# Attention q/k loads with 16 outer rows instead of 3, and softmax sums inverted once per batch as 128x64, in a hybrid attention/expert layer

**Profile.** How to read it: one execution, slowest core, us unless ns; L and a number is a source line. 1 busy time by engine, 2 the same in 40 slices (tenths; PEclk the granted TensorE clock), 3 DMA queues, 4 the chain that set the end, 5 groups by cost and what they waited for, 6 DMA issues and landing times. The chain is left out here.

```text
span 2013.0 us, 31666 instructions
## 1 busy us (share of the span) xinstructions
PE 1493.7 (74%) x10596; PEld 1077.7 (54%) x10596; DVE 1091.9 (54%) x1899; ACT 781.1 (39%) x1279; POOL 265.7 (13%) x316
## 2 busy tenths in 40 slices
PE   6847766676667777667667644469998899978999
PEld 5734433343335544334334323357887777756887
DVE  6645544444428755344445438875656566645444
ACT  3204433443441224344344341125555344424554
POOL 3000100100102201010010013330000222211000
PEclk8867877777888858677777776769999899988999
DMA  8952222222225532222222223100000000000000
GB/s 291 354 215 93 90 87 95 91 83 92 90 75 184 197 107 100 87 89 80 92 91 82 89 82 105 62 21 0 1 0 0 4 1 0 0 1 11 22 21 32
DMA packets 65505, 161.97 MB, mean 80 GB/s; under 512 B 6432, under 2 KB 16288, under 8 KB 64160
## 3 DMA queue, kind: packets, MB, share of 16 engines
q1 hardware_dynamic: 55200, 127.58, 17.4%
q0 software_dynamic: 10240, 33.56, 5.1%
HBM read 93.49 MB, written 67.11 MB: 80 GB/s over the span
## 5 line engine op out<-in xcount | busy, mean ns | idle before, releaser
L677 DVE TENSOR_REDUCE attn_block_max<-bank 128x4 f32<-128x512 f32 x640 | 414.2, 683 | 366.8 <-PE bank L732 361.6
L651 ACT ACTIVATE attn_probs<-bank 128x512 f32<-128x512 f32 x640 | 355.2, 597 | 561.3 <-PE bank L732 558.4
L752 PE MATMUL bank<-q,k 49*128 49x512 f32 (+3 forms) x1024 | 343.1, 416 | 278.0 <-DMA q<-attn_shift_rows 187.8
L739 PE MATMUL bank<-k,q 48*128 48x512 f32 (+3 forms) x1024 | 367.5, 448 | 22.2 <-PEq L275 16.0
L1324 PE MATMUL bank<-xt_sb,ffn_w 128*128 128x512 f32 (+1 forms) x1536 | 372.4, 403 | 5.1 <-POOL ffn_w L1208 5.1
L752 PEld LDWEIGHTS bank<-q,k 49*128 49x128 f32 x1024 | 189.5, 219 | 343.7 <-DMA q<-attn_shift_rows 151.4
L1324 PEld LDWEIGHTS bank<-xt_sb,ffn_w 128*128 128x128 f32 x1536 | 292.2, 192 | 75.3 <-POOL ffn_w L1208 5.3
L1268 DVE TENSOR_TENSOR ffn_acc<-ffn_acc,ffn_relu 128x512 f32<-128x512 f32 x224 | 154.2, 691 | 178.7 <-ACT ffn_relu L1230 178.7
L1230 ACT ACTIVATE ffn_relu<-bank,ffn_bias_e,ffn_share 128x512 f32<-128x512 f32 x224 | 174.3, 778 | 151.3 <-PE bank L1324 151.3
L732 PE MATMUL bank<-later,pick 64*128 64x128 bf16 (+2 forms) x1280 | 224.4, 264 | 0.0
L732 PE MATMUL bank<-earlier,pick 64*128 64x128 bf16 (+2 forms) x1280 | 217.2, 258 | 0.0
(11 more groups left out here) (146 smaller groups left out, 1707.8 us busy)
## 6 DMA issues: line engine op xcount, KB each, us to landing
k<-k_parts SPq DMA_DIRECT2D x128, 192.0 KB
q<-q_parts SPq DMA_DIRECT2D x128, 192.0 KB
attn_v<-v_ones POOLq DMA_DIRECT2D x64, 256.0 KB, 7.2
weighed<-attn_raw POOLq DMA_DIRECT2D x64, 256.0 KB, 6.2
q_parts<-qkv_out_parts SPq DMA_DIRECT2D x16, 512.0 KB, 4.8
k_parts<-qkv_out_parts SPq DMA_DIRECT2D x16, 512.0 KB, 4.1
v_ones<-qkv_v SPq DMA_DIRECT2D x8, 1024.0 KB, 7.0
q_parts<-conv_out_parts SPq DMA_DIRECT2D x16, 512.0 KB, 3.2
```

Source lines behind the costliest of these rows:

```text
L651: act.activation(probs[r % 2][:, u, :], exp_bank[bank_of(u)][:, :], ACT.Exp, scale=SCALE).then_inc(s_exp_read, 1)
L677: dve.tensor_reduce(out, blocks, AX.X, ALU.max).then_inc(s_max_read, 1)
L739: pe.matmul(max_bank[bank_of(u)][:, c:c + w], q[r][at:at + ROWS, h, qt * P:(qt + 1) * P], k[r][at:at + ROWS, h, 0:w], start=(c == 0), stop ...
L752: pe.matmul(exp_bank[bank_of(u)][:, c:c + w], k[r][at:at + ROWS + 1, h, kt * P:(kt + 1) * P], q[r][at:at + ROWS + 1, h, kt * P:S], start=( ...
```

**Old kernel.**

- time, median of 3 runs (lowest to highest): 2022.04 us (2016.47 to 2028.52)
- the profiled execution: time, span: 2014.66 us, 2013.0 us
- busy in the span: TensorE, VectorE, ScalarE, GpSimd: 1493.7, 1091.9, 781.1, 265.7 us
- mean granted TensorE clock: 0.824
- first attention, TensorE active from about / until about: 147 / 590 us
- convolution, until about: 707 us
- second attention, until about: 1190 us
- projection with the second layer norm, until about: 1350 us
- q and k loads: number, size: 256, 192 KB each

**Computes.**

```python
def _L0_attn_a_ref(x, Wqkv_w, Wqkv_b, conv_w, conv_b, out_w, out_b):
    b, s, d = x.shape
    qkv = (x @ Wqkv_w.T + Wqkv_b).reshape(b, s, 3, NUM_HEADS, HEAD_DIM)
    q, k, v = (qkv[:, :, 0], qkv[:, :, 1], qkv[:, :, 2])
    ctx = _causal_attn(q, k, v)            # softmax(q k^T / 4, causal) v
    ctx_c = ctx.reshape(b, s, d).transpose(0, 2, 1)
    conv_out = conv1d(ctx_c, conv_w, padding=1) + conv_b[None, :, None]
    q2 = conv_out.transpose(0, 2, 1).reshape(b, s, NUM_HEADS, HEAD_DIM)
    ctx2 = _causal_attn(q2, k, v)
    return ctx2.reshape(b, s, d) @ out_w.T + out_b

x = x + attn_a(layernorm(x));  x = x + ffn(layernorm(x))
x = x + attn_b(layernorm(x));  x = x + ffn(layernorm(x))
```

**Change tried.** Two things change. In the loads of q and k the DRAM rows are given in the order (d, part), so that the outer dimension has 16 entries and the next has 3, where it had 3 and then 16; the rows reach the buffers in the new order in both q and k. The softmax sums of a sequence are read back as one 128x64 tile (without the 16 repeats), inverted and stored to a DRAM tensor while the attention works on the next sequence; the sums of the last sequence are inverted at the start of the stage that follows. The convolution and the projection read the inverses, repeated over 16 partitions by the DMA, and no longer invert on VectorE.

```diff
+        self.inverse = nc.dram_tensor("inverse", [B, P, H * S // P], F32, kind="Internal").ap()
...
+BY_BATCH = (RING + 2, 5)
...
+def sums_of(weighed, b):
+
+    return weighed[bass.ds(NG * b, NG), :, 1, 0].rearrange("g h (n t) -> (g h) n t", t=H * S // P)
...
                 rows = src[:, first + i * ROWS_OUT:first + (i + 1) * ROWS_OUT, :]
                 sp.dma_start(dst[r][TILE * i:TILE * i + ROWS, :, :].rearrange("c h t -> c (h t)").bitcast(F32),
-                             rows.rearrange("s (d h) t -> s d (h t)", h=PER_TILE)).then_inc(self.s_loaded[r], 16)
+                             rows.rearrange("s (d h) t -> d s (h t)", h=PER_TILE)).then_inc(self.s_loaded[r], 16)
...
+        def ends_batch(i, r, after):
+
+            return r == after and not (isinstance(i, int) and i < RING)
...
+                    if ends_batch(i, r, 1):
+                        for s in s_weighed:
+                            pool.wait_ge(s, 16 * 2 * turn)
+                        if not (isinstance(turn, int) and turn == 1):
+                            pool.wait_ge(s_inverse_out, 16 * (turn - 1))
+                        pool.dma_start(sums[:, :], sums_of(sh.weighed, turn - 1)).then_inc(s_sums, 16)
+                    if ends_batch(i, r, 3):
+                        pool.wait_ge(s_inverse, turn)
+                        pool.dma_start(sh.inverse[turn - 1], sums[:, :]).then_inc(s_inverse_out, 16)
+                each_group(pool, step, *BY_BATCH)
...
-                        maxima(i + 2, r + 2, range(2, UNITS))
-                each_group(dve, step)
+                        maxima(i + 2, r + 2, range(2, UNITS // 2))
+                    if ends_batch(i, r, 2):
+                        wait_apart(dve, s_sums, 16 * turn)
+                        dve.reciprocal(sums[:, :], sums[:, :]).then_inc(s_inverse, 1)
+                    if far:
+                        maxima(i + 2, r + 2, range(UNITS // 2, UNITS))
+                each_group(dve, step, *BY_BATCH)
...
-            for n, dst in enumerate((self.ratio[p][k], self.sums[p][k])):
-                sp.dma_start(dst[:, :], groups[:, :, n].rearrange("g h c t -> (g h) c t")).then_inc(self.s_in[p], 16)
-
-    def invert(self, dve, b, p, half):
-        dve.wait_ge(self.s_in[p], 16 * 2 * KT * (half + 1))
+            sp.dma_start(self.ratio[p][k][:, :], groups[:, :, 0].rearrange("g h c t -> (g h) c t")).then_inc(self.s_in[p], 16)
+            rows = self.sh.inverse[b].rearrange("(h n) t -> h (n t)", h=H)[k * (H // KT):(k + 1) * (H // KT), :]
+            sp.dma_start(self.inverse[p][k][:, :], rows.unsqueeze(1).broadcast_to([H // KT, HD, S])).then_inc(self.s_in[p], 16)
+
+    def load_last_sums(self, sp):
+        sp.dma_start(self.sums[:, :], sums_of(self.sh.weighed, B - 1)).then_inc(self.s_sums, 16)
+
+    def invert_last(self, dve):
+        dve.wait_ge(self.s_sums, 16)
+        dve.reciprocal(self.sums[:, :], self.sums[:, :]).then_inc(self.s_inverse, 1)
+
+    def store_last(self, sp):
+        sp.wait_ge(self.s_inverse, 1)
+        sp.dma_start(self.sh.inverse[B - 1], self.sums[:, :]).then_inc(self.s_stored, 16)
+        sp.wait_ge(self.s_stored, 16)
+
+    def multiply(self, pool, b, p, half):
+        pool.wait_ge(self.s_in[p], 16 * 2 * KT * (half + 1))
         for k in range(KT):
-            dve.reciprocal(self.sums[p][k][:, :], self.sums[p][k][:, :]).then_inc(self.s_recip, 1)
-
-    def multiply(self, pool, b, p):
-        for k in range(KT):
-            pool.wait_ge(self.s_recip, KT * b + k + 1)
             wait_apart(pool, self.s_ratio, KT * b + k)
-            pool.tensor_tensor(self.ratio[p][k][:, :], self.ratio[p][k][:, :], self.sums[p][k][:, :],
+            pool.tensor_tensor(self.ratio[p][k][:, :], self.ratio[p][k][:, :], self.inverse[p][k][:, :],
                                ALU.mult).then_inc(self.s_ratio, 1)
...
+                context.load_last_sums(sp)
+                context.store_last(sp)
...
-                context.invert(dve, 0, 0, 0)
                 for t in range(TAPS):
                     cut = slice(t * D, (t + 1) * D)
                     split_weights(None, dve, raw[:, :, cut], wp[0][:, :, cut], wp[1][:, :, cut],
                                   sh.s_later_w, 48, s_whi, s_wlo, t + 1)
                     if t == 0:
                         context.take_lo(dve, 0, 0)
-
-                def step(b, p, half, first, last):
-                    if not last:
-                        context.invert(dve, b + 1, 1 - p, half + p)
+                context.invert_last(dve)
+
+                def step(b, p, half, first, last):
                     out.low(dve, b, 0)
```

More of the change, by code:

```diff
@@ L449 @@
 UNITS = TILES * KINDS
+RING = NG
 WEIGH_AT = {2: (0,), 5: (1, 3), 8: (2,)}
 TURN_AT = 3
+BY_BATCH = (RING + 2, 5)
 READY = {0: 6, 1: 8, 3: 8, 2: 10}
@@ L454 @@
 EARLIER = ((1, slice(0, P), slice(0, P)), (0, slice(0, TILE), slice(TILE, P)))
-RING = NG
 def bank_of(u):
@@ L570, in attention, with each_group @@
         s_weighed = [sem(f"weighed{i}") for i in two]
+        s_sums, s_inverse, s_inverse_out = sem("sums"), sem("inverse"), sem("inverse_out")
         weighed = [(s, 16 * (GROUPS // 2)) for s in s_weighed]
-        def each_group(eng, step, head=2):
+        sums = sb("sums", [P, H * S // P])
+        def each_group(eng, step, head=2, turns=(GROUPS - RING) // RING):
             for i in range(head):
                 step(i, i % RING, i // RING)
-            with eng.Fori(0, (GROUPS - RING) // RING) as t:
+            with eng.Fori(0, turns) as t:
                 for n in range(head, head + RING):
                     step(RING * t + n, n % RING, t + n // RING)
-            for i in range(GROUPS - RING + head, GROUPS):
+            for i in range(RING * turns + head, GROUPS):
                 step(i, i % RING, i // RING)
+        def ends_batch(i, r, after):
+            return r == after and not (isinstance(i, int) and i < RING)
         def there(i, n):
@@ L630, in step @@
                         store_weighed(i - 1, r + 1)
-                each_group(pool, step)
+                    if ends_batch(i, r, 1):
[8 more added lines that the diff above has]
+                each_group(pool, step, *BY_BATCH)
                 store_weighed(GROUPS - 1, GROUPS - 1)
-                for s, value in weighed:
+                for s, value in weighed + [(s_inverse_out, 16 * (B - 1))]:
                     pool.wait_ge(s, value)
@@ L825, in __init__ @@
         self.sh, self.weighed, self.hi, self.lo = sh, weighed, hi, lo
-        self.sums = [[sb(f"sums{p}{k}") for k in range(KT)] for p in range(2)]
+        self.sums = ctx.enter_context(nc.sbuf_tensor(f"{name}_sums", [P, H * S // P], F32))
+        self.inverse = [[sb(f"inverse{p}{k}") for k in range(KT)] for p in range(2)]
         self.ratio = [[sb(f"ratio{p}{k}") for k in range(KT)] for p in range(2)]
         self.s_in = [sem(f"in{p}") for p in range(2)]
-        self.s_recip, self.s_ratio, self.s_hi, self.s_lo = sem("recip"), sem("ratio"), sem("hi"), sem("lo")
+        self.s_ratio, self.s_hi, self.s_lo = sem("ratio"), sem("hi"), sem("lo")
+        self.s_sums, self.s_inverse, self.s_stored = sem("sums"), sem("inverse"), sem("stored")
     def wait_stores(self, sp):
@@ L905, in _ @@
                 pool.wait_ge(s_zero, 4 * KT)
-                context.multiply(pool, 0, 0)
+                context.multiply(pool, 0, 0, 0)
                 def step(b, p, half, first, last):
                     if not last:
-                        context.multiply(pool, b + 1, 1 - p)
+                        context.multiply(pool, b + 1, 1 - p, half + p)
                 each_batch(pool, step)
```

**Estimate beforehand.** The prediction took q and k loads on three of 16 DMA engines to bound TensorE in the attentions. It summed 2022 - 162 - 190 - 30 - 40 = 1600 us and predicted 1605 us, range 1560 to 1690.

**After the run.** Faster: a run takes 20.9% less time than it did.

| | before | after |
|---|---|---|
| time, median (lowest to highest) | 2025.28 us (2016.47 to 2029.14) | 1601.06 us (1599.36 to 1601.38) |
| ratio after / before, 95% interval | | 0.7908, 0.7879 to 0.7938 |
| span of the profiled execution | 2013.0 us | 1599.5 us |
| mean granted TensorE clock | 0.824 | 0.923 |

The account below looks back on a forecast made before the run.

Parts of the forecast that it names:

- The bound in the attentions: Attentions: TensorE is bound by the q and k loads, not its work; DMA share 0.19 in stops and busy stretches.
- Why three engines: q and k loads: 3 outer rows use three engines of 16; with 16 outer rows all 16 share a load.
- The pace of a group: Attentions: each group takes the unstalled 8.5 us; 33 such steps are 281 us for each attention.
- savings of 162 and 190 us: First attention 443 to about 281 us, 162 us saved; second 483 to about 290, about 190 us saved.
- The second term: Second attention: 483 us becomes about 290 us with its start, about 190 us saved.
- The clock: Attentions: unstalled groups run at a TensorE clock of 1.00.
- The inversions off VectorE: Convolution and projection: inversions of 52.5 us in each leave VectorE.
- 40 us in the projection: Projection, bound by VectorE (45.2 us busy of 50): about 40 us of the inversions' share is saved.
- 30 us in the convolution: Convolution: TensorE's 74 us of matmuls become the limit in place of 117 us for the stage; 30 us counted.
- The small inversions: Attentions and each stage's start: new inversions of about 0.4 us a batch hide or cost some us.
- The way to no gain: Whole kernel: loads stay slow, round trips eat the inversions' 70 us, about 2020 us; within 0.5% 0.02, slower 0.01.

**Why the prediction was right.**

- **The bound in the attentions.** The prediction said that the q and k loads, and not TensorE's work, set the pace of the attentions, since the DMA share stood at 0.19 (3 of 16 engines) both in TensorE's stops and in busy stretches. That holds, and it is the main cause of the measured outcome: with the order of the rows in the loads changed and nothing else, the kernel took 0.8155 of its former time (1643.0 us), and TensorE's waits for the store of the maxima, up to 10 us each before, came to 1.8 us in all. By the spans that is 373 of the 413.5 us saved. With the rows left as they were and only the inversions changed, it took 1952.49 us and the share stood at 0.19 as before.
- **Why three engines.** The prediction read the 3 outer rows as three engines. The share is a mean over 16 engines, so the count is an inference, but it holds at three sizes. With each load cut into DMAs of 8 outer rows the share settled at 0.50 to 0.52; with 16 it reaches about 1.0; and with 16 rows for each DMA but the rows in their old order and places the kernel took 1593.67 us, so neither the order of reads nor the place in the buffer matters. The store of the maxima is small (8 KB), but the DMAs issued ahead of it kept those engines busy. In the kernel before, a store issued at 302.3 us let TensorE go on only at 316.8 us. At a share of 0.19 the DMAs moved 72 to 76 GB/s, so by this estimate the four loads of a group (0.786 MB) took 10 to 11 us, and the loads of one group could begin only when a buffer came free.
- **The pace of a group.** The prediction took the unstalled group of 8.5 us, read from two neighbouring starts of loads, for all 33 steps of an attention, which gave 281 us and savings of 162 and 190 us. Most groups do take 8.5 to 8.6 us, and the attentions fell from 455.8 to 296.0 us and from 463.9 to 292.2 us. The savings are 159.8 and 171.7 us; with the 9.2 us by which the first store of the maxima comes earlier they are 341 us against 352. The second term was too high by 18 us: its stage was reckoned from 707 us, the end of the convolution, with 9 us allowed for the start, and the start-up between there and the first store took 13.6 us before and 13.0 us after; the groups themselves took 292.2 us and not 281 us.
- **The clock.** The prediction used a clock of 1.00 throughout. The attentions were granted 0.77 and 0.75 before and 0.95 and 0.94 after. Nothing in the change touches TensorE's work; in the kernel before, long stops left it at the lower level when work came back. Behind the stop that ended at 316.8 us it stood there for some 6 us of work:

```profile
318.00:320.00 2.00, 2.00 (x18) 1.31 (x20) 1.38 (x2) 1.43 (x3) 0.00 (x0) 0.50 0.19 76
320.00:322.00 2.00, 2.00 (x11) 0.26 (x5) 0.06 (x1) 0.26 (x1) 0.00 (x0) 0.50 0.20 80
```

The same 3312 matmuls kept TensorE busy for 313.9 and 324.4 us in the two attentions before and for 281.5 and 282.1 us after, so some 75 of the 331.5 us saved there are clock. The Trainium skill, "TensorE: Matmul & The Clock Gate", section "Part 1: The HAM clock gate", states that the lower level is the default and that activity lifts it. The traces agree, 0.50 in the stops of 10 us and 1.00 in most of the unbroken work; the exceptions are told with the small inversions.

- **The inversions off VectorE.** The prediction counted 40 us in the projection and 30 us in the convolution. These stages fell by 48.3 and 23.0 us; with the inversions alone changed by 44.9 and 14.2 us, and with the rows alone by 1.7 and 6.8 us. The projection was bound by VectorE, whose busy time there fell from 125.2 to 75.0 us, so nearly all of its 52.5 us of inversions came back. In the convolution this step missed: the inversions gave half of the 30 us. The prediction let TensorE's matmuls, 71 us after, become the stage's limit, but TensorE still waited 24.1 us there for its input (43.3 us before), 20.4 us of it at the start, where loads, product and split come ahead of the first matmul.
- **The small inversions.** Here another step missed, though it moved the sum little: the prediction let the small inversions in the attention hide or cost some us. Each took 0.55 us and not 0.4 us, but the cost lay in VectorE's wait for their 32 KB load, up to 2.24 us, once every fourth group. TensorE then stopped for up to 1.63 us, and twice its clock fell to 0.50 for the greater part of a group although it was busy again; those two groups took 12.8 and 13.1 us in place of 8.6 us. Without any small inversion in them the attentions took 283.0 and 285.7 us, against 296.0 and 292.2 us with the whole change. With the inversion merely moved behind the maxima of its group they took 284.1 and 284.0 us, and the kernel 1587.55 us (a ratio of 0.7866 against 0.7908, with overlapping intervals). So the change as made gives back about 19 us of the loads' gain, and by spans the two parts, each alone, save 373 and 57.5 us, and together 413.5 us.
- **The size.** That 1605 us lies 4 us from the measured 1601.06 us is in part luck. The savings of 190 and 30 us were 18 and 7 us too high; the 40 us was 8 us too low, and the 9.2 us by which the first attention starts earlier were not counted. These partly cancel.
- **The way to no gain.** The prediction's other outcome, about 2020 us, needed a share of 0.19 that did not come from the outer rows, and inversions whose gain was eaten by the new round trips through DRAM. Neither occurred: with the inversions alone changed the kernel took 1952.49 us, 57.5 us less by span, round trips included.

**What to carry to other kernels.**

Where a stage's DMA share stands at a flat k/16 while the engines wait, look at the outer dimension of the transfers before their bytes: three outer rows of 16 each and 16 outer rows of three each move the same packets, at 0.19 and at about 1.0 of the engines. A small transfer issued behind such loads pays for them (here 14.5 us passed from the issue of an 8 KB store to TensorE going on), so it is the first wait to look at. Once TensorE sets the pace without gaps, a wait of 2 us on another engine is no longer free: place work that needs a fresh load late in its group. With the clock that fell behind them, two stops of TensorE of 1.6 us lengthened their groups by 4.2 and 4.5 us.

**What the runs showed of the hardware.**

- Short stops can cost more than their length. After stops of TensorE of 1.63 and 1.58 us (kernel after) and one of 1.33 us (the kernel with loads of 8 outer rows) the granted clock fell to 0.50 for some 6 us although TensorE was busy again. VectorE's other waits of about 1.5 us in the first attention of the kernel after stopped TensorE for 0.85 us at most, lengthened their group by about 1.2 us and left the clock at 1.00. But length alone does not decide it: in the kernel with loads of 8 outer rows the clock fell behind a stop of 1.10 us (at 669 us) and stayed at 1.00 behind one of 1.55 us (at 689 us). What sets one apart from the other stays open.
- The time to issue a load on SyncE's queue does not follow its size. The median issue of a k load was 749 ns with 3 outer rows of 16, 587 ns with 16 outer rows of three (the same bytes), 693 ns with 8 outer rows of three, which is half the bytes, and 316 ns for 16 single rows, a third of them. Twelve DMAs of 16 single rows for each group took less time on the queue (302.0 to 307.6 us) than eight of 8 by 3 (302.9 to 309.5 us).
